# Experts' results added batch by batch inside the last attention's pipeline, with a wide router and another order of first tiles

## The chip, the cores and the metric

The kernel runs on one core of a Trainium2 chip. The metric is the device time of one execution in microseconds (us), lower is better. Engines are TensorE (PE; its weight loads are listed as PEld), VectorE (DVE), ScalarE (ACT), GpSimd (POOL) and SyncE (SP, which here only issues transfers).

## The reference

x is float32 [4, 1024, 256] and passes eight layers of the form x + tanh(g) * f(layernorm(x)). The change touches three of them and what lies between: the attention of level 2, the mixture of experts of level 2, the attention of level 3. Cut to these:

```
def _L2_xattn_ref(x_q, x_kv, attn_mask, key_padding_mask, Wq, Wk, Wv, Wo):    # 16 heads of 16, 77 keys
    scores = jnp.einsum('bhqd,bhkd->bhqk', q, k) / jnp.sqrt(jnp.float32(hd))
    scores = scores + attn_mask
    scores = jnp.where(key_padding_mask[:, None, None, :], -jnp.inf, scores)
    w = jax.nn.softmax(scores, axis=-1)
    return jnp.einsum('bhqk,bhkd->bhqd', w, v)....reshape(b, tq, d) @ Wo.T

def _L2_ffn_ref(x, Wr, br, W1, b1, W2, b2):                                   # 16 experts, 4096 tokens, top 2
    logits = (xt @ Wr + br) / TEMP
    w, idx = jax.lax.top_k(jax.nn.softmax(logits, axis=-1), TOP_K)
    w = w / jnp.clip(jnp.sum(w, axis=-1, keepdims=True), 1e-09)
    h = jax.nn.gelu(jnp.einsum('td,edh->teh', xt, W1) + b1, approximate=False)
    o = jnp.einsum('teh,eho->teo', h, W2) + b2
    y = xt + jnp.einsum('teo,te->to', o, comb)

def _L3_xattn_ref(query, key, value, mask, W_q, b_q, W_k, b_k, W_v, b_v, W_o, b_o):
    scores = jnp.einsum('bhqd,bhkd->bhqk', q, k) / jnp.sqrt(jnp.float32(D_K))
    scores = jnp.where(mask, scores, jnp.finfo(scores.dtype).min)
    return (softmax(scores) @ v)....reshape(b, -1, D_MODEL) @ W_o.T + b_o

x = x + jnp.tanh(g_xattn[2]) * _L2_xattn_ref(_layernorm(x), ctx, ctx, ...)
x = x + jnp.tanh(g_ffn[2]) * _L2_ffn_ref(_layernorm(x), ...)
x = x + jnp.tanh(g_xattn[3]) * _L3_xattn_ref(_layernorm(x), ctx, ctx, mask, ...)
x = x + jnp.tanh(g_ffn[3]) * _L3_ffn_ref(_layernorm(x), ...)
```

## The kernel before

x stays in SBUF as 32 tiles of 128 tokens by 256 (`all_x`); eight tiles are a batch (TB = 8). Eight stages follow one another with a barrier between them: attention and feed-forward of levels 0 to 3. A name such as `l3x_pr` is tile `pr` of the attention of level 3, `moe_` marks the expert stage, `l3f_` the last one. `all_stats` holds mean and variance of each tile, from which `norm_vector` (or `norm_range` for some tiles) computes `all_rstd` and `all_shift` in a chain of 19 small instructions at a stage's start.

The order of the work is written by hand for each engine. `unrolled(n, parts)` takes a list of (part, lead) and writes, for step s from minus the largest lead to n - 1, each part in the order of the list for tile s + lead. An engine works strictly in that order, and semaphores tie the engines together; the names in the list thus say what stands behind what.

**The attentions of levels 2 and 3** (`stage_mha`, l2x and l3x). Lead steps project keys and values, build `kbd` (keys by head, `first_keys`) and `vrow` (values, turned on TensorE from `vbd`: `first_values`). In the steady state step s does for VectorE: `scale_o(s)` (reciprocal L2173 of the softmax sums, and the scaled output), `norm(s+4)` (L190), `masked_scores(s+2)` (L2156), `shift(0)` and `shift(1)` of tile s+2 (maximum L2165 and subtraction L2167), between them `update(s)` (L2184, x gets its output, and its statistics L195), and `context` in some steps (value blocks of the next batch, L2098). ScalarE copies PSUM results (L2389, L2402, L2395, L2415) and computes the exponentials (L2407). GpSimd adds the output bias `brow` to x (L2210) and builds keys. TensorE turns, projects, scores (L2291), multiplies by values (L2322) and by the output matrix (L2336). `out_bias` computes the bias row from the value bias on TensorE and VectorE (L2138, L2139).

**The expert stage** (moe). The router, per tile: VectorE's norm (L190), two transposes (L2725), four recorded matmuls of the tile as stationary operand by `wr` of 16 columns (L2735), top two in groups of four tiles (`best`, L2555 to L2563), and a store of the normed tile to DRAM. Then comes the ranking on VectorE, then 79 tiles of sorted tokens pass through the experts' matrices, and their rows are scattered to `moe_results` in DRAM. At the end (the tail) SP loads these results (L2535, 16 transfers of 512 KB; k = 0 for the first choice and k = 1 for the second), ScalarE scales the first by its weight `tgw` (L2848), GpSimd adds it to x (L2714), VectorE adds the second (L2658), and computes the statistics of the new x (L195), 32 tiles each. A barrier follows, then the attention of level 3.

## Time and profile before

| | us |
|---|---|
| three runs | 1990.23, 1992.68, 1996.04; median 1992.68 |
| the profiled execution | 1990.66 |
| its span in the trace | 1988.7 |
| PE busy | 1665.2 (84%) |
| PEld busy | 1281.5 (64%) |
| DVE busy | 1147.6 (58%) |
| ACT busy | 886.7 (45%) |
| POOL busy | 321.3 (16%) |

The shares are averages over eight stages with different limits, so the stages are to be read one by one: each time in the rows is in us from the start of the span. "PEclk" is the clock that TensorE was granted as a part of full speed: 0.50 is 1.2 GHz, 1.00 is 2.4 GHz. In a timeline, what stands in brackets is how long the engine had been idle and what released it.

### The profile page before, as it was taken

What the parts mean: (1) busy time and instruction counts of PE and PEld (TensorE: products, weight loads), DVE (VectorE), ACT (ScalarE), POOL (GpSimd) and SP (SyncE); (2) the same over time, 40 slices, a digit from 0 to 9 for tenths busy, and PEclk for the clock granted to TensorE, in tenths of its full rate; (3) what the DMA queues carried; (4) which work ended last, traced back from release to release, by engine and by line L of the source; (5) the groups of instructions that cost most, each with busy time, mean ns of one, the idle gap of its engine ahead of it and who ended that gap; (6) DMA issues with size and microseconds to landing.
All of it is one profiled execution on the core that took longest, in us unless ns stands there. A gap on an engine that the chain in (4) does not pass through costs nothing. (4 is left out here: it accounts for less than half of the span.)

```text
span 1988.7 us, 30162 instructions
## 1 busy us (share of the span) xinstructions
PE 1665.2 (84%) x10213; PEld 1281.5 (64%) x10213; DVE 1147.6 (58%) x2495; ACT 886.7 (45%) x1809; POOL 321.3 (16%) x359
## 2 busy tenths in 40 slices
PE   6894678885789997789997669999953999969998
PEld 4452345555567665588886659999942888854446
DVE  5664567774445556789886653322246889852115
ACT  2333567664433221256663245555543566623223
POOL 0000000000000002211110055555552111001110
PEclk9897799998889998899998569999986999989999
DMA  5001000003000000100001912222252000010002
GB/s 150 1 1 43 0 0 1 1 0 114 1 1 1 1 1 9 29 1 1 2 2 53 389 54 73 73 70 73 73 163 67 1 1 1 1 46 0 1 0 85
DMA packets 64798, 78.80 MB, mean 40 GB/s; under 512 B 15131, under 2 KB 54607, under 8 KB 64271
## 3 DMA queue, kind: packets, MB, share of 16 engines
q1 hardware_dynamic: 46711, 49.20, 7.5%
q0 software_dynamic: 7584, 20.72, 3.2%
q10 hardware_dynamic: 10360, 7.01, 1.1%
q8 instruction: 85, 1.39, 0.3%
q14 instruction: 58, 0.48, 0.1%
HBM read 58.17 MB, written 18.74 MB: 39 GB/s over the span
## 5 line engine op out<-in xcount | busy, mean ns | idle before, releaser
L2778 PEld LDWEIGHTS moe_bank<-moe_xt,moe_w1e 128*128 128x128 f32 x1264 | 155.1, 194 | 5.8 <-DVE moe_xt L2636 1.9
L2778 PE MATMUL moe_bank<-moe_xt,moe_w1e 128*128 128x128 f32 x1264 | 155.8, 277 | 1.1 <-DVE moe_xt L2636 1.1
L2788 PE MATMUL moe_bank<-moe_w,moe_xin 128*128 x632 | 149.4, 380 | 0.0
L2839 ACT ACTIVATE moe_xin<-moe_bank,moe_b 128x128 f32<-128x128 f32 x316 | 90.5, 368 | 124.3 <-PE moe_bank L2778 124.2
L376 PE MATMUL l0f_hb<-l0f_xt,l0f_w 128*128 128x512 f32 x256 | 125.2, 620 | 5.6 <-DVE l0f_a L307 3.8
L1078 POOL TENSOR_TENSOR all_x<-all_x,l1f_bias 128x256 f32 x32 | 23.1, 724 | 648.1 <-DVE l1f_xn L190 648.1
L2788 PEld LDWEIGHTS moe_bank<-moe_w,moe_xin 128*128 128x128 f32 x632 | 114.1, 190 | 12.2
L195 DVE BATCH_NORM_STATS2 all_stats<-all_x 128x6 f32<-128x256 f32 (+1 forms) x256 | 104.1, 422 | 8.4
L2645 DVE TENSOR_TENSOR moe_y<-moe_bank,moe_b2r 128x256 f32<-128x256 f32 x79 | 33.6, 425 | 118.4 <-PE moe_bank L2788 118.4
L2705 POOL DMA_INDIRECT moe_results<-moe_y,moe_row x79 | 78.0, 988 | 125.2 <-DVE moe_y L2645 121.9
L2636 DVE COPY moe_xt<-moe_bank 128x256 f32<-128x256 f32 x79 | 33.6, 425 | 107.0 <-PE moe_bank L2766 107.0
L1892 PE MATMUL l3f_bank<-l3f_xt,l3f_wx 128*128 128x512 f32 x192 | 86.4, 600 | 0.0
L2830 ACT ACTIVATE moe_w1e<-moe_w 128x1024 f32 x79 | 83.5, 1058 | 3.7 <-issue 1.8
L2322 PE MATMUL l2x_o_bank<-l2x_vrow,l2x_pt 128*128 128x136 f32 (+1 forms) x640 | 82.3, 284 | 2.9 <-DVE l2x_brow L2139 2.9
L2322 PE MATMUL l3x_o_bank<-l3x_vrow,l3x_pt 128*128 128x136 f32 (+1 forms) x640 | 82.1, 284 | 2.9 <-DVE l3x_brow L2139 2.9
L1967 ACT ACTIVATE l3f_gate<-l3f_bank,l3f_bg 128x512 f32<-128x512 f32 x48 | 32.9, 687 | 115.1 <-PE l3f_bank L1900 105.4
L2700 POOL DMA_INDIRECT moe_xin<-moe_inputs,moe_token x79 | 76.8, 972 | 26.3 <-PE moe_bank L2766 21.9
L2322 PEld LDWEIGHTS l2x_o_bank<-l2x_vrow,l2x_pt 128*128 128x128 f32 (+1 forms) x640 | 78.1, 193 | 3.5 <-issue 3.1
L2322 PEld LDWEIGHTS l3x_o_bank<-l3x_vrow,l3x_pt 128*128 128x128 f32 (+1 forms) x640 | 77.8, 193 | 3.5 <-issue 3.1
L376 PEld LDWEIGHTS l0f_hb<-l0f_xt,l0f_w 128*128 128x128 f32 x256 | 46.5, 199 | 47.7 <-issue 46.7
L305 DVE SCALAR_TENSOR_TENSOR l0f_a<-l0f_hb,l0f_cw,l0f_a 128x1023 f32<-128x1023 f32 x32 | 41.0, 1283 | 61.2 <-ACT l0f_a L487 61.2
L1900 PE MATMUL l3f_bank<-l3f_ct,l3f_wc 128*128 128x512 f32 x144 | 63.8, 592 | 0.0
(468 smaller groups left out, 3796.7 us busy)
## 6 DMA issues: line engine op xcount, KB each, us to landing
moe_w<-in_L_ffn_W SPq DMA_DIRECT2D x32, 512.0 KB
moe_w<-moe_results SPq DMA_DIRECT2D x16, 512.0 KB, 8.9
all_x<-in_x SPq DMA_DIRECT2D x4, 1024.0 KB, 14.1
out_x<-all_x SPq DMA_DIRECT2D x8, 512.0 KB, 2.9
l0f_w<-in_L_ffn_w_T SPq DMA_DIRECT2D x2, 1024.0 KB
moe_inputs<-moe_xin ACTq DMA_DIRECT2D x16, 128.0 KB, 5.6
moe_inputs<-moe_w1e ACTq DMA_DIRECT2D x16, 128.0 KB, 5.2
moe_b2r<-in_L_ffn_b SPq DMA_DIRECT2D x1, 2048.0 KB, 11.6
```

Source lines behind the costliest of these rows:

```text
L195: return nc.vector.bn_stats(sh.stats[:, ds(t * 6, 6)], x_tile(sh, t))
L305: k.link(nc.vector.scalar_tensor_tensor(a[:, u, 1:S], h[:, 0:S - 1], cw[:, m, 0:1], a[:, u, 1:S], ALU.mult, ALU.add))
L376: ins = nc.tensor.matmul(hb[g % 2][:, half * 512:(half + 1) * 512], w1[:, d, m * P:(m + 1) * P], xt[:, b % 2, d, half * 512:(half + 1) * 5 ...
L1892: ins = nc.tensor.matmul(bank[3 * m + k][:, :], wx[:, k, c, m * P:(m + 1) * P], xt[:, c, b * S + j * G:b * S + (j + 1) * G], start=(c == 0 ...
L1900: ins = nc.tensor.matmul(bank[3 * m + k][:, :], wc[:, k, c, m * P:(m + 1) * P], ct[:, b % 2, c, j * G:(j + 1) * G], start=False, stop=(c = ...
L2322: ins = nc.tensor.matmul(o_bank[:, m * VW:(m + 1) * VW], pt[0:rows(i), u, n, j * P:(j + 1) * P], vrow[0:rows(i), ds((t // TB) * (DC * NV * ...
L2700: nc.gpsimd.indirect_dma_start(out=gathered(t), out_offset=None, in_=xnd, in_offset=bass.IndirectOffsetOnAxis(ap=token[:, t:t + 1], axis=0 ...
L2705: nc.gpsimd.indirect_dma_start(out=ys, out_offset=bass.IndirectOffsetOnAxis(ap=row[:, t:t + 1], axis=0), in_=y[:, u, :], in_offset=None).t ...
L2778: ins = nc.tensor.matmul(out, w1e[:, at:at + P], xt[:, u, c * P:(c + 1) * P], start=(c == 0), stop=(c == DC - 1))
L2788: ins = nc.tensor.matmul(bank[4 + u][:, 0:D], ht[:, u, c * P:(c + 1) * P], w2[:, ds(e * (HC * D) + c * D, D)], start=(c == 0), stop=(c == ...
L2830: nc.scalar.activation(w1e[:, u * DC * HID:(u + 1) * DC * HID], w1[:, ds(e * (DC * HID), DC * HID)], ACT.Copy).then_inc(s.w1e_ready, 1)
L2839: ins = nc.scalar.activation(ht[:, u, m * P:(m + 1) * P], bank[1 + u][:, m * P:(m + 1) * P], ACT.Gelu, bias=b1[:, ds(e * HC + m, 1)])
```

## The change

Four edits, in the order of the program:

1. In both attentions the parts are listed in another order: the first values go ahead of the masked scores, the bias row is computed two steps ahead instead of one, and TensorE does `out_bias` ahead of `first_values`. The bias transfers have semaphores of their own, and ScalarE does one small exponential ahead of all (`warm`).
2. The router works on four tiles at once: `wr` is the stationary operand, the transposed tokens are the moving one (512 columns), the 16 x 512 logits get their bias on ScalarE and are transposed back. Its work space lies in the space of the weights of experts 14 and 15, whose loads wait for it. Normed tiles are stored in pairs.
3. The tail of the expert stage is gone.
4. The attention of level 3 (`arriving=True`) does the tail's work: the first eight tiles before anything else on their engines, tiles 8 to 15 in pairs in the four lead steps, tiles 16 to 31 one a step in steps 0 to 15. The results pass through a ring of 24 tiles. When the eighth tile of a batch has arrived, `norm_range` computes its norm.

The diff, cut to its core:

```diff
 def stage_mha(...):
+        if arriving:
+            res = s.sb("res", [P, TOP, RING, D])
...
             def _(sp):
+                def results(q):
+                    if q * QT >= RING:
+                        sp.wait_ge(s.met, q * QT - RING + QT)
+                    for k in range(TOP):
+                        at = (k * T + q * QT) * P
+                        sp.dma_start(res[:, k, q * QT % RING:q * QT % RING + QT, :], ...).then_inc(res_loaded[k][q], 16)
...
             def _(dve):
-                c = norm_vector(nc, dve, sh, s)
+                def arrive(t):
+                    dve.wait_ge(s.summed, t + 1)
+                    dve.wait_ge(res_loaded[1][t // QT], 16)
+                    nc.vector.scalar_tensor_tensor(x_tile(sh, t), res[:, 1, t % RING, :], sh.tgw[:, 1, t:t + 1], x_tile(sh, t),
+                                                   ALU.mult, ALU.add).then_inc(s.arrived, 1)
+                    dve.wait_ge(s.arrived, t + 1)
+                    tile_stats(nc, sh, t).then_inc(s.met, 1)
+                    if t % TB == TB - 1:
+                        dve.wait_ge(s.met, t + 1)
+                        norm_range(nc, c, sh, t + 1 - TB, t + 1)
+                def arrivals(t, u):
+                    if t < 4:
+                        arrive(TB + 2 * t)
+                        arrive(TB + 2 * t + 1)
+                    elif t < 4 + 2 * TB:
+                        arrive(2 * TB + t - 4)
+                if arriving:
+                    for t in range(TB):
+                        arrive(t)
...
-                unrolled(T, [(scale_o, 0), (norm, 4), (first_keys, 3), (masked_scores, 2), (shift(0), 2), (update, 0), (shift(1), 2), (first_values, 2),
-                             (out_bias, 1), (context, 0)])
+                unrolled(T, [(scale_o, 0), (norm, 4), (first_keys, 3), (first_values, 2), (masked_scores, 2), (shift(0), 2), (update, 0), (shift(1), 2),
+                             (out_bias, 2), (context, 0), (arrivals, 4)])
             def _(pool):
+                def arrive(t):
+                    pool.wait_ge(s.scaled, t + 1)
+                    nc.gpsimd.tensor_tensor(x_tile(sh, t), x_tile(sh, t), res[:, 0, t % RING, :], ALU.add).then_inc(s.summed, 1)
-                unrolled(T, [(bias, 2), (keys, 0)])
+                unrolled(T, [(arrivals, 4), (bias, 2), (keys, 0)])
             def _(pe):
-                unrolled(T, [(turn, 3), (scores, 2), (turn_o, 0), (query, 3), (output, 0), (values_projection, 3), (first_values, 2), (out_bias, 2), (values, 1), (context, 0)])
+                unrolled(T, [(turn, 3), (scores, 2), (turn_o, 0), (query, 3), (output, 0), (values_projection, 3), (out_bias, 2), (first_values, 2), (values, 1), (context, 0)])
             def _(act):
+                nc.scalar.activation(warm[:, :], sh.gates[:, 0:1], ACT.Exp)
+                def arrive(t):
+                    act.wait_ge(res_loaded[0][t // QT], 16)
+                    at = res[:, 0, t % RING, :]
+                    nc.scalar.activation(at, at, ACT.Copy, scale=sh.tgw[:, 0, t:t + 1]).then_inc(s.scaled, 1)
-                unrolled(T, [(copy_x, 3), (copy_o, 0), (copy_q, 3), (values_projection, 3), (copy_p, 1), (exps(0), 2), (exps(1), 2), (first_values, 2), (context, 0)])
+                unrolled(T, [(copy_x, 3), (copy_o, 0), (copy_q, 3), (values_projection, 3), (copy_p, 1), (first_values, 2), (exps(0), 2), (exps(1), 2), (context, 0), (arrivals, 4)])
...
 def stage_l2_ffn(...):
                 for e in range(EXPERTS):
+                    if e == EXPERTS - 2:
+                        sp.wait_ge(s.lgt_ps, T // QT)
+                    if e == EXPERTS - 1:
+                        sp.wait_ge(s.lg_ps, T // QT)
...
-                for q in range(T // QT):
-                    for k in range(TOP):
-                        sp.dma_start(results[:, k, q * QT:(q + 1) * QT, :], ...)
...
-                unrolled(T, [(add, 1), (stats, 0)])
...
+                def logits(q, u):
+                    pe.wait_ge(s.xt_ready, 2 * q + 2)
                     for c in range(DC):
-                        ins = nc.tensor.transpose(bank[t % 4][:, c * P:(c + 1) * P], xn(t)[:, c * P:(c + 1) * P], sh.ident[:, :])
+                        ins = nc.tensor.matmul(bank[4 + u][0:EXPERTS, :], wr[:, c, :], xq[:, u, c, :], start=(c == 0), stop=(c == DC - 1))
+                def back(q, u):
+                    for j in range(QT):
+                        ins = nc.tensor.transpose(bank[6 + u][:, j * EXPERTS:(j + 1) * EXPERTS], lgt[:, u, j * P:(j + 1) * P],
+                                                  sh.ident[0:EXPERTS, 0:EXPERTS])
-                unrolled(T, [(front, 3), (back, 0)])
+                unrolled(T // QT, [(front, 2), (logits, 1), (back, 0)])
```

VectorE's program in one step of the steady part of the last attention (l3x), before:

```order
L2173 RECIPROCAL l3x_ri<-l3x_o_bank 128x16
L2176 TENSOR_TENSOR l3x_o<-l3x_o_bank,l3x_ri 128x256
L190 TENSOR_SCALAR l3x_xn<-all_x,all_rstd,all_shift 128x256
L2156 TENSOR_TENSOR l3x_pr<-l3x_score,l3x_mask_t 128x616 x2
L2165 TENSOR_REDUCE l3x_mx<-l3x_pr 128x8
L2167 TENSOR_TENSOR l3x_pr<-l3x_pr,l3x_mx 128x616
L2184 TENSOR_TENSOR all_x<-l3x_o_bank,all_x 128x256
L195 BN_STATS all_stats<-all_x 128x6
L2165 TENSOR_REDUCE l3x_mx<-l3x_pr 128x8
L2167 TENSOR_TENSOR l3x_pr<-l3x_pr,l3x_mx 128x616
L2173 RECIPROCAL l3x_ri<-l3x_o_bank 128x16
```

And the step with a value block after the change, L2223 standing for L2173 and so on:

```order
L2206 TENSOR_TENSOR l3x_pr<-l3x_score,l3x_mask_t 128x616 x2
L2215 TENSOR_REDUCE l3x_mx<-l3x_pr 128x8
L2217 TENSOR_TENSOR l3x_pr<-l3x_pr,l3x_mx 128x616
L2234 TENSOR_TENSOR all_x<-l3x_o_bank,all_x 128x256
L195 BN_STATS all_stats<-all_x 128x6
L2215 TENSOR_REDUCE l3x_mx<-l3x_pr 128x8
L2217 TENSOR_TENSOR l3x_pr<-l3x_pr,l3x_mx 128x616
L2143 TENSOR_TENSOR l3x_vbd<-l3x_vt,l3x_hm 128x616
L2110 SCALAR_TENSOR_TENSOR all_x<-l3x_res,all_tgw,all_x 128x256
L195 BN_STATS all_stats<-all_x 128x6
L2223 RECIPROCAL l3x_ri<-l3x_o_bank 128x16
```

Behind the second subtraction (L2217, and the value block in some steps) now stand the second result's add (L2110) and the statistics of the arriving tile, ahead of the next step's reciprocal.

ScalarE's program in one such step after the change, from one scaling to the next (L2497 are the two exponentials of tile s+2):

```order
L2424 ACTIVATE l3x_res<-l3x_res,all_tgw 128x256
L2477 ACTIVATE l3x_xt<-l3x_x_bank 128x256
L2492 ACTIVATE l3x_ot<-l3x_o_bank 128x256
L2485 ACTIVATE l3x_qt<-l3x_x_bank,l3x_bq 128x128 x2
L2505 ACTIVATE l3x_pt<-l3x_p_bank 128x512 x2
L2505 ACTIVATE l3x_pt<-l3x_p_bank 104x256
L2497 ACTIVATE l3x_pr<-l3x_pr 128x616 x2
L2424 ACTIVATE l3x_res<-l3x_res,all_tgw 128x256
```

The scaling of the arriving tile (L2424) stands behind both exponentials and ahead of the next step's copies.

TensorE's program in the router, before, its first tiles (x2 counts the matmuls as written, one for each half of the 256 channels):

```order
L2725 MATMUL moe_bank<-all_ident,moe_xin 128x128 x8
L2735 MATMUL moe_bank<-moe_wr,moe_xt 128x16 x2
L2725 MATMUL moe_bank<-all_ident,moe_xin 128x128 x2
L2735 MATMUL moe_bank<-moe_wr,moe_xt 128x16 x2
L2725 MATMUL moe_bank<-all_ident,moe_xin 128x128 x2
```

And after, its first quads of four tiles:

```order
L2799 MATMUL moe_bank<-all_ident,moe_xin 128x128 x16
L2807 MATMUL moe_bank<-moe_w,moe_wr 16x512 x2
L2799 MATMUL moe_bank<-all_ident,moe_w1e 128x128 x8
L2807 MATMUL moe_bank<-moe_w,moe_wr 16x512 x2
L2815 MATMUL moe_bank<-all_ident,moe_w 128x16 x4
L2799 MATMUL moe_bank<-all_ident,moe_w1e 128x128 x8
L2807 MATMUL moe_bank<-moe_w,moe_wr 16x512 x2
```

The 16-column matmuls with the tokens as stationary operand (L2735) are replaced by two of 512 columns with `wr` stationary (L2807), and four short transposes (L2815).

VectorE's program at the start of the attention of level 2, after the change, from the mask on:

```order
L2152 SCALAR_TENSOR_TENSOR l2x_mask_t<-l2x_keyrow,l2x_mraw 128x616
L2165 COPY l2x_bvb<-l2x_bv 128x256
L190 TENSOR_SCALAR l2x_xn<-all_x,all_rstd,all_shift 128x256
L2143 TENSOR_TENSOR l2x_vbd<-l2x_vt,l2x_hm 128x616 x2
L2206 TENSOR_TENSOR l2x_pr<-l2x_score,l2x_mask_t 128x616 x2
L2215 TENSOR_REDUCE l2x_mx<-l2x_pr 128x8
L2217 TENSOR_TENSOR l2x_pr<-l2x_pr,l2x_mx 128x616
L2215 TENSOR_REDUCE l2x_mx<-l2x_pr 128x8
L2217 TENSOR_TENSOR l2x_pr<-l2x_pr,l2x_mx 128x616
L2188 TENSOR_TENSOR l2x_brow<-l2x_o_bank,l2x_brow 128x256
L2189 TENSOR_SCALAR l2x_brow<-l2x_brow,all_gates 128x256
L190 TENSOR_SCALAR l2x_xn<-all_x,all_rstd,all_shift 128x256
```

The value blocks (L2143, before L2098) and the bias row (L2188 and L2189, before L2138 and L2139) stood before the change behind the first tile's and behind the second tile's subtractions.

## Rows read from the trace of the kernel before

**Rows 1.** Windows of the router, the tail and the last attention.

```profile
core 0: us, PE busy (x) PEld busy (x) DVE busy (x) ACT busy (x) POOL busy (x), PEclk, DMA share, GB/s
1083.00:1127.60 44.60, 38.02 (x192) 37.94 (x192) 24.64 (x155) 13.58 (x33) 1.94 (x10) 0.50 1.01 354
1471.80:1505.40 33.60, 0.00 (x0) 0.00 (x0) 28.07 (x64) 13.64 (x32) 27.34 (x32) 0.51 0.79 250
1544.00:1772.30 228.30, 210.60 (x1922) 187.54 (x1920) 195.69 (x345) 131.93 (x284) 27.51 (x34) 1.00 0.01 1
```

**Rows 2.** Timelines and tile view (ns min/median/max) of the tail.

```profile
1471.78 19.70 SPq L2535 DMA_DIRECT2D moe_w<-moe_results  x16
1475.70 1.70 ACT L2848 ACTIVATE moe_w<-moe_w,moe_tgw 128x256 f32<-128x256 f32 x4 [9.46 <-DMA moe_w<-moe_results]
L2714 POOL TENSOR_TENSOR all_x<-all_x,moe_w x32: 712/902/908, 1476.4 to 1502.8; 128x256 f32<-128x256 f32 x32
L2658 DVE SCALAR_TENSOR_TENSOR all_x<-moe_w,moe_tgw,all_x x32: 462/604/939, 1477.3 to 1504.3; 128x256 f32<-128x256 f32 x32
L195 DVE BATCH_NORM_STATS2 all_stats<-all_x x32: 403/414/416, 1478.9 to 1505.0; 128x6 f32<-128x256 f32 x32
```

**Rows 3.** Timeline of VectorE at the start of the last attention.

```profile
1509.18 0.22 DVE L146 TENSOR_TENSOR all_var<-all_stats 128x32 f32<-128x32 f32 x1 [3.79 <-PEq L107]
...
1513.04 0.19 DVE L153 SCALAR_TENSOR_TENSOR all_shift<-all_mean,all_rstd 128x32 f32<-128x32 f32 x1
1515.62 0.25 DVE L2093 TENSOR_SCALAR l3x_bk<-l3x_bk 128x2 f32<-128x2 f32 x1 [2.39 <-DMA l3x_brow<-in_L_xattn_b_o]
...
1543.94 0.26 DVE L2173 RECIPROCAL l3x_ri<-l3x_o_bank 128x16 f32<-128x16 f32 x1 [4.37 <-PE l3x_o_bank L2322]
```

**Rows 4.** Timelines of VectorE and ScalarE in steps 1 to 16.

```profile
1551.21 0.26 DVE L2173 RECIPROCAL l3x_ri<-l3x_o_bank 128x16 f32<-128x16 f32 x1 [0.69 <-PE l3x_o_bank L2322]
1556.83 0.80 DVE L2167 TENSOR_TENSOR l3x_pr<-l3x_pr,l3x_mx 128x616 f32<-128x616 f32 x1
1557.66 0.72 ACT L2407 ACTIVATE l3x_pr<-l3x_pr 128x616 f32<-128x616 f32 x1 [0.71 <-DVE l3x_pr L2167]
1565.88 0.69 ACT L2365 ACTIVATE l3x_vrow<-l3x_p_bank,all_gates 128x512 f32<-128x512 f32 x1 [0.38 <-PE l3x_p_bank L2232]
1660.08 0.26 DVE L2173 RECIPROCAL l3x_ri<-l3x_o_bank 128x16 f32<-128x16 f32 x1 [0.69 <-PE l3x_o_bank L2322]
```

**Rows 5.** Timeline of VectorE at the router's start and end.

```profile
1087.63 2.67 DVE L190 TENSOR_SCALAR moe_xin<-all_x,all_rstd,all_shift 128x256 f32<-128x256 f32 x8
1127.66 0.22 DVE L2568 TENSOR_TENSOR moe_dv<-moe_y 128x32 f32<-128x32 f32 x1
```

**Rows 6.** Timelines of TensorE, at half clock (first) and at full clock.

```profile
1088.19 1.94 PE L2725 MATMUL moe_bank<-all_ident,moe_xin 128*128 128x128 f32 x8 [7.12 <-DVE moe_xin L190]
1046.04 1.04 PE L2307 MATMUL l2x_p_bank<-all_ident,l2x_pr 128*128 128x128 f32 x8
1798.22 5.32 PE L1892 MATMUL l3f_bank<-l3f_xt,l3f_wx 128*128 128x512 f32 x12
1040.61 2.51 PE L2322 MATMUL l2x_o_bank<-l2x_vrow,l2x_pt 128*128 128x136 f32 x20
```

**Rows 7.** Windows of the last stage's start, columns as in rows 1.

```profile
1792.00:1793.00 1.00, 1.00 (x3) 0.48 (x3) 0.00 (x0) 0.59 (x2) 0.00 (x0) 0.50 0.00 0
1793.00:1794.00 1.00, 1.00 (x4) 0.46 (x3) 0.00 (x0) 0.00 (x0) 0.00 (x0) 0.87 0.07 16
```

**Rows 8.** Timelines of VectorE and TensorE at the start of the attention of level 2.

```profile
833.35 1.51 DVE L2156 TENSOR_TENSOR l2x_pr<-l2x_score,l2x_mask_t 128x616 f32<-128x616 f32 x2 [2.27 <-PE l2x_score L2291]
850.06 0.35 DVE L2139 TENSOR_SCALAR l2x_brow<-l2x_brow,all_gates 128x256 f32<-128x256 f32 x1
850.67 4.22 PE L2322 MATMUL l2x_o_bank<-l2x_vrow,l2x_pt 128*128 128x136 f32 x20 [2.92 <-DVE l2x_brow L2139]
854.93 0.26 DVE L2173 RECIPROCAL l2x_ri<-l2x_o_bank 128x16 f32<-128x16 f32 x1 [4.52 <-PE l2x_o_bank L2322]
```

175 lines of the change are left out of this document (109 added, 66 removed).

## Prediction

> **What bounds the kernel now.** The profiled execution took 1990.66 us: 1988.7 us of span and some 2.0 around it. It lies 2.0 below the median of the runs shown, 1992.68, so the sum is made against 1990.66, and a distance of 2 is noise. I read the windows by stage first, then the timelines of the four places that the change touches.
>
> The windows show three different limits [rows 1]. In the router TensorE is busy 38.02 of 44.60 us at half clock, its weight loads 37.94. In the tail of the expert stage TensorE does nothing: the transfers (DMA share 0.79), GpSimd (27.34) and VectorE (28.07 of 33.60) share the time. In the steady part of the last attention VectorE has 195.69 of 228.30, TensorE 210.60, ScalarE 131.93.
>
> **Tail: removed.** It begins with the first load of results at 1471.78 [rows 2]. The next stage's VectorE starts at 1509.18, after 3.79 idle across the barrier [rows 3]; the end of the tail is thus 1505.39. Without the tail the stage starts at 1471.78 + 3.7 = 1475.5 instead of 1509.1: **−33.6**. None of its work is gone: 32 scalings, 32 GpSimd adds, 32 VectorE adds and 32 statistics come back in the last attention, with the same 16 loads of 512 KB, now issued by SP of that stage.
>
> **Start of the last attention.** Before, VectorE computes the norm of all tiles from 1509.18 to 1513.2 (19 small instructions, 4.1 us), waits 2.39 for the bias and scales bk at 1515.62 [rows 3]. After, eight tiles must arrive first. The first result needed 3.9 us from issue to ScalarE's first scaling (1471.78 to 1475.70) [rows 2]. Now the two weight matrices (0.5 MB) are ahead of it on SP, and the ScalarE queue loads beside it, so I put the first k=0 block at 6.5 to 7 and the k=1 block at 8.3 us after the start. Then eight tiles pass at about GpSimd's pace of 0.9 each (0.902 together, 0.712 alone [rows 2]): start + 16. The norm of these eight takes 4.1 as before, since its instructions are bound by their fixed cost. bk is scaled at start + 20.1 instead of + 6.5: +13.6.
>
> From bk to the first reciprocal it was 28.3 us (1515.62 to 1543.94 [rows 3]). After, tiles 8 to 15 arrive in pairs in the four lead steps, and on every engine stand in program order among the key, value and mask work: 8 tiles at 0.98 = 7.8, another norm 4.1, VectorE's own work 15.2, and the waits that remain of the old ones 7.9: 35.1, or +6.8. Both together: **+20.4**, the first reciprocal at start + 55.2 instead of + 34.8.
>
> **Steady steps 0 to 15: the largest term.** The order on VectorE puts the arrival of tile 16+s at the end of step s, behind both shifts of tile s+2. On ScalarE the scaling of tile 16+s stands behind both exponentials of tile s+2, the second of which waits for the very shift that VectorE has just ended. So what comes in is a chain in which VectorE waits: shift, exp, scaling, GpSimd's add, VectorE's add, statistics. VectorE can't go on with the reciprocal of the next step in that time, since it stands in the queue behind.
>
> Worked out from one step [rows 4]: reciprocal at 1551.21, shift from 1556.83 for 0.80: the shift ends 6.42 after the reciprocal. The exponential starts at 1557.66 and takes 0.72, so it ends 0.76 after the shift. The scaling adds 0.43 (four took 1.70 [rows 2]): 1.2. GpSimd's add takes 0.71 to 0.90: 2.0. VectorE's add 0.46 to 0.60 and the statistics 0.41 [rows 2]: 3.2. A step is 6.42 + 3.2 = 9.6 (bounds 9.3 and 9.9) instead of 7.11. The old idle of 0.69 before the reciprocal is used up in this. Sixteen steps: 153.6. In steps 7 and 15 a batch is complete and its norm takes 4.1 each, 8.1. In the six steps with value copies for the next batch (ScalarE L2365, 0.69, and TensorE's transposes ahead of it [rows 4]) these stand ahead of the scaling too: 1.3 each, 7.8. Together 169.5, against 116.1 before (reciprocals 0 and 16: 1543.94 and 1660.08 [rows 3, 4]): **+53.4**. Steps 16 to 31 and the last stage stay as they are. GpSimd's bias adds and SP's waits for free ring slots cost nothing: GpSimd is busy 27.51 of 228.30 there [rows 1], and SP loads the next results some ten tiles before their use.
>
> So the last attention with the tail comes to −33.6 + 20.4 + 53.4 = **+40.2**.
>
> **Router: wide.** Before, a tile costs two transposes and four 16-column matmuls of which each loads 128x128 weights: 192 matmul records in all, at clock 0.50; from 1087.63 to 1127.66 it is 40.0 us [rows 1, 5]. After, four tiles take 8 transposes, 2 matmuls of 16x512 and 4 short transposes back. At half clock 8 transposes take 1.94 (at 1088.19), at full clock 1.04 (at 1046.04) [rows 6]. The profile records a float matmul as two (four matmuls a tile were written as two), so the wide ones are four records of 512 columns; in the last stage twelve such took 5.32 at full clock [rows 6], 0.43 each, and I take double at half: 1.7 or 3.4. With 0.5 or 0.8 for the short ones it is 3.2 or 6.1 a quad. VectorE needs 2.66 a quad (4 x 0.34, eight norms took 2.67 [rows 5], and 1.3 for the top two, an estimate from the quads of before), so TensorE still sets the pace. Does the clock rise? In the last stage it was 0.50 in the first us of 512-column matmuls, after transposes, and 0.87 in the second [rows 7]. I take half clock for the first third (to about 1095.7) and full clock after: the last top two near 1119.7, **−7.9**. After the router VectorE alone sets the time of the ranking, so all of it passes on. The waits of the weight loads for experts 14 and 15, which lie where the router now has its work space, cost nothing: their turn on SP comes at 1129, the router is done by 1120. Bounds: −14 if warm throughout (8 x 3.2 = 26 for 40.0), +9.9 if cold throughout (8 x 6.1 = 49 and one top two).
>
> The Trainium skill ("TensorE: Matmul & The Clock Gate", Part 4: PE-mode transpose) says that transposes don't count as work for the clock; the trace agrees as far as it goes (TensorE full for 38 us at 0.50 with two transposes in six instructions), and were the 512-column matmuls too few between them, this sum would have +9.9 in place of −7.9.
>
> **The other attention's start.** Before: scores masked from 833.35, the value blocks only behind both subtractions, the bias row from 850.06, and the first values matmuls wait 2.92 for it, run 4.22 at a low clock until the first reciprocal at 854.93 [rows 8]. After, the value blocks (two of 0.75, 0.45 of it in the idle before) go ahead of the mask: 834.4. Mask and two rounds of maximum and subtraction take 4.5 (833.35 to the blocks' old place), the bias row 0.8: 839.7. TensorE meanwhile turns the second and third tile and the weights, about 4 us: the values matmuls start at 843.8 without waiting for the bias row and, at full clock, take 2.5, as twenty such do at 1040.61 [rows 6], the reciprocal at 846.4. Gain 8.5, or 6.8 if they take 4.22: **−8.0**. In the last attention the same reordering is in the 35.1 above, and worth little there, since the arrivals set the pace. The early exponential that loads ScalarE's table, and the split of the bias loads, I count at nothing: ScalarE waits for bk longer than either takes. The barrier is also at zero: its 3.79 [rows 3] may shrink or grow by 2 with the semaphores that the stages now own.
>
> **Sum.** −8.0 − 7.9 + 40.2 = +24.3: 1990.66 + 24.3 = **2015.0 us**.
>
> **Rivals.** (B) The arrivals fit into VectorE's slack: if the scalings ran ahead, so that VectorE found its tile summed, a step would cost only its own 0.9 less the idle 0.69, some 0.25, or 4 in all, with 8.1 for the norms. Sum −33.6 + 20.4 + 4 + 8.1 − 15.9 = −17.0: **1974**, faster. It decides whether ScalarE's scaling waits for the same step's exponentials; the order says so. (C) TensorE's clock falls in the longer steps, where it has some 2 us idle in 9.6: behind an idle stretch of 2.92 the values matmuls took 4.22 instead of 2.5 us [rows 8]. Another 1.7 a step in some 12 steps: **2035**. (D) The router stays cold, the wide form then costs more than it replaces, +9.9 for −7.9: +17.8, **2033**. (E) GpSimd and VectorE exclude each other on a port: were VectorE's add to wait each step for a GpSimd bias add that began just before it (0.71), +11, **2026**. The rows speak against it: both adds together had a pitch of 0.87 in the tail, below 0.60 + 0.41 + 0.902 [rows 2]. The Trainium skill ("SBUF — State Buffer", SBUF: two separate sides) calls that pair an exclusive lock; the rows show only that each gets longer beside the other.
>
> **Chances and range.** My case 0.62; B 0.13, C 0.11, D 0.09, E 0.05. 0.3% (6 us) is about what a measurement of this kernel can tell from no change. The likeliest case's own range is 2005 to 2025 (0.3 a step either way is 5, the start 3, the router 4). The range holds it, E, C, D and half the way to B: 1990 to 2042, leaving out B and the worse sums of C with D. Faster is B, 0.13; from the lower tail of my case and of E I put 0.05 within 0.3%; the rest, 0.82, is slower.
>
> **What would show it.** The last attention begins near 1460 (1475.5 less the two gains), the first reciprocal 55 us later; steps of 9.6 between reciprocals for 16 steps, VectorE's add L2110 idle ahead of it some 1.5 to 2 us with GpSimd as releaser, then steps of 7.1. The router's later quads at clock 1.00 with 3.2 us each. B would be right if L2110 never waited; C if the windows of steps 0 to 15 showed a clock below 0.9; D if the router's windows stayed at 0.50. The prediction is wrong above all if the arrival chain is hidden by work that I count ahead of it.

## The result and the profile after

The changed kernel takes 2034.45 us (median of four runs, 2032.01 to 2039.05) against 1992.28 us before; the ratio is 1.0212, with a 95% interval of 1.0188 to 1.0237. It is slower by 42 us. The forecast was 2015 with a range of 1990 to 2042.

The profiled execution took 2035.65 us, 45.0 more than that of before. The table sets the stages side by side. A stage here lasts from its own first transfer to that of the next stage, so the barrier ahead of the next stage is in it.

| stage | before | after | difference | forecast |
|---|---|---|---|---|
| attention and feed-forward of level 0 | 473.4 | 472.9 | −0.5 | 0 |
| attention of level 1 (not touched) | 292.3 | 299.2 | +6.9 | 0 |
| feed-forward of level 1 (not touched) | 53.8 | 53.8 | 0 | 0 |
| attention of level 2 | 262.4 | 253.9 | −8.6 | −8.0 |
| experts, with the tail before | 426.0 | 386.6 | −39.3 | −41.5 |
| attention of level 3 | 263.2 | 349.7 | +86.5 | +73.8 |
| last feed-forward | 216.4 | 216.4 | 0 | 0 |

The timelines of the changed kernel show where these stages begin (columns as ahead of the prediction):

```profile
773.37 0.38 SPq L1033 DMA_DIRECT2D l1f_w<-in_L_ffn_weight_T  x1
827.21 0.38 SPq L2081 DMA_DIRECT2D l2x_wk<-in_L_xattn_Wk_T  x1
1081.06 0.37 SPq L2610 DMA_DIRECT2D moe_wr<-in_L_ffn_Wr  x1
1467.69 0.37 SPq L2081 DMA_DIRECT2D l3x_wk<-in_L_xattn_W_k_T  x1
1817.35 0.37 SPq L1780 DMA_DIRECT2D l3f_wx<-in_L_ffn_wf_T  x1
```

**The attention of level 2**, timelines of VectorE and TensorE at its start, which answer to [rows 8]:

```profile
839.19 1.51 DVE L2143 TENSOR_TENSOR l2x_vbd<-l2x_vt,l2x_hm 128x616 f32<-128x616 f32 x2 [1.48 <-ACT l2x_vt L2462]
845.56 0.35 DVE L2189 TENSOR_SCALAR l2x_brow<-l2x_brow,all_gates 128x256 f32<-128x256 f32 x1
849.32 3.29 PE L2388 MATMUL l2x_o_bank<-l2x_vrow,l2x_pt 128*128 128x136 f32 x20
852.64 0.26 DVE L2223 RECIPROCAL l2x_ri<-l2x_o_bank 128x16 f32<-128x16 f32 x1 [1.56 <-PE l2x_o_bank L2388]
```

The bias row is ready long before the values matmuls, which wait for nothing and take 3.29 instead of 4.22. From the stage's start to the first reciprocal it is 25.4 us instead of 34.2.

**The router**, windows, TensorE and the end on VectorE, which answer to [rows 1, 5]:

```profile
1085.50:1090.00 4.50, 3.60 (x17) 3.32 (x18) 4.48 (x14) 1.79 (x3) 0.00 (x0) 0.51 1.08 374
1090.00:1095.00 5.00, 5.00 (x22) 1.77 (x21) 0.78 (x3) 2.63 (x5) 0.00 (x0) 1.00 1.07 377
```

```profile
1094.97 1.09 PE L2799 MATMUL moe_bank<-all_ident,moe_w1e 128*128 128x128 f32 x8
1095.99 1.89 PE L2807 MATMUL moe_bank<-moe_w,moe_wr 128*16 128x512 f32 x4
1097.82 0.42 PE L2815 MATMUL moe_bank<-all_ident,moe_w 16*128 16x16 f32 x4
```

```profile
1115.90 0.21 DVE L2656 TENSOR_TENSOR moe_dv<-moe_y 128x32 f32<-128x32 f32 x1
```

TensorE is at full clock from 1090 on, a quad of four tiles costs 3.2 us (1.09 + 1.89 + 0.42, overlapped), and the top two end 34.8 us after the stage's start instead of 44.5 (1127.66 less 1083.18).

**The attention of level 3.** First its start on VectorE, to be read against [rows 3]: the first arrival, bk behind eight arrivals and a norm, and the first reciprocal, 56.4 us after the stage's start instead of 34.8.

```profile
1478.37 0.88 DVE L2110 SCALAR_TENSOR_TENSOR all_x<-l3x_res,all_tgw,all_x 128x256 f32<-128x256 f32 x1 [19.07 <-POOL all_x L2246]
1489.36 0.17 DVE L2139 TENSOR_SCALAR l3x_bk<-l3x_bk 128x2 f32<-128x2 f32 x1
1524.10 0.26 DVE L2223 RECIPROCAL l3x_ri<-l3x_o_bank 128x16 f32<-128x16 f32 x1
```

Then the end of one steady step, on VectorE, ScalarE and GpSimd:

```profile
1540.73 0.80 DVE L2217 TENSOR_TENSOR l3x_pr<-l3x_pr,l3x_mx 128x616 f32<-128x616 f32 x1
1541.45 0.79 DVE L2143 TENSOR_TENSOR l3x_vbd<-l3x_vt,l3x_hm 128x616 f32<-128x616 f32 x1
1543.51 0.93 DVE L2110 SCALAR_TENSOR_TENSOR all_x<-l3x_res,all_tgw,all_x 128x256 f32<-128x256 f32 x1 [1.27 <-POOL all_x L2246]
1544.47 0.43 DVE L195 BATCH_NORM_STATS2 all_stats<-all_x 128x6 f32<-128x256 f32 x1
1544.82 0.24 DVE L2223 RECIPROCAL l3x_ri<-l3x_o_bank 128x16 f32<-128x16 f32 x1
```

```profile
1541.56 0.72 ACT L2497 ACTIVATE l3x_pr<-l3x_pr 128x616 f32<-128x616 f32 x1 [0.68 <-DVE l3x_pr L2217]
1542.18 0.49 ACT L2424 ACTIVATE l3x_res<-l3x_res,all_tgw 128x256 f32<-128x256 f32 x1
```

```profile
1542.76 0.72 POOL L2246 TENSOR_TENSOR all_x<-all_x,l3x_res 128x256 f32<-128x256 f32 x1 [8.18 <-ACT l3x_res L2424]
1543.44 0.72 POOL L2276 TENSOR_TENSOR all_x<-all_x,l3x_brow 128x256 f32<-128x256 f32 x1
```

This is the chain: shift (ends 1541.53), exponential (1541.56), scaling (1542.18), GpSimd's add (1542.76), VectorE's add (1543.51), statistics, reciprocal (1544.82). GpSimd had been idle for 8.18 us. From the shift's end to the reciprocal it is 3.29 us. The value block (L2143), which VectorE has in steps 1, 2, 9 and 10, lies inside the wait. Over the sixteen steps VectorE waited 39.1 us for GpSimd's add, 1.3 to 4.1 at a time, and its own add took 0.93 each time.

Last, windows from one reciprocal to the next (columns as in [rows 1]): steps 0, 1, 3, 5, 6, 7 and 14, and the second step behind the arrivals.

```profile
1524.10:1535.24 11.14, 9.32 (x62) 8.24 (x62) 7.54 (x14) 4.54 (x10) 1.41 (x2) 0.73 0.00 0
1535.24:1544.82 9.58, 6.75 (x62) 5.99 (x62) 8.13 (x16) 4.47 (x10) 1.40 (x2) 1.00 0.01 3
...
1555.46:1567.31 11.85, 8.79 (x66) 7.57 (x66) 7.82 (x15) 5.05 (x11) 2.06 (x3) 0.86 0.00 1
...
1579.15:1588.74 9.59, 6.01 (x46) 5.42 (x46) 7.44 (x15) 4.47 (x10) 2.07 (x3) 1.00 0.01 3
1588.74:1599.16 10.42, 7.50 (x78) 6.60 (x78) 7.52 (x15) 4.47 (x10) 2.10 (x3) 1.00 0.01 2
1599.16:1612.45 13.29, 6.80 (x62) 6.00 (x62) 10.52 (x33) 4.48 (x10) 1.41 (x2) 0.99 0.00 1
...
1676.53:1689.08 12.55, 10.54 (x78) 9.18 (x78) 7.62 (x15) 4.49 (x10) 2.10 (x3) 0.73 0.00 1
...
1711.84:1718.96 7.12, 6.72 (x64) 6.00 (x62) 6.96 (x13) 4.14 (x9) 1.92 (x2) 1.00 0.00 0
```

A plain step takes 9.58 at full clock, 7.12 when the arrivals are over. Where the granted clock is 0.73 the plain step takes 11.14. The clock was below 0.90 in seven of the sixteen steps (0, 3, 4, 8, 12, 13, 14), and in the step behind the sixteenth, which took 8.92. Steps 2, 3, 4, 10, 11 and 12 have ScalarE's value copies in them; those of them at full clock (2, 10 and 11) take 10.65. Step 6 has none and is long at full clock, 10.42. Timelines of TensorE and GpSimd show why:

```profile
1589.58 0.81 PE L2357 MATMUL l3x_score<-l3x_kbd,l3x_qt 32*128 32x154 f32 x16 [3.26 <-POOL l3x_kbd L2075]
```

```profile
1586.67 0.72 POOL L2246 TENSOR_TENSOR all_x<-all_x,l3x_res 128x256 f32<-128x256 f32 x1 [8.18 <-ACT l3x_res L2424]
1587.35 0.72 POOL L2276 TENSOR_TENSOR all_x<-all_x,l3x_brow 128x256 f32<-128x256 f32 x1
1588.03 1.40 POOL L2075 TENSOR_TENSOR l3x_kbd<-l3x_kt,l3x_hm 128x616 f32<-128x616 f32 x1
```

The key block for the next batch (L2075) stands behind the arrival's add on GpSimd, which waited 8.18 for the scaling, and the scores of that batch's first tile wait 3.26 for it.

### The profile page after: what moved, and what is told of

Same layout as the page of the kernel before. It is cut to its first block and busy times, and to the rows that moved or that the text cites. A ratio compares the mean times of both kernels' runs of the same rounds, so it can differ in the third digit from the quotient of the medians.

```text
span 2033.7 us, 30048 instructions
## 1 busy us (share of the span) xinstructions
PE 1677.9 (83%) x10149; PEld 1274.1 (63%) x10149; DVE 1163.8 (57%) x2552; ACT 885.7 (44%) x1803; POOL 318.8 (16%) x359
## 6 DMA issues: line engine op xcount, KB each, us to landing
all_x<-in_x SPq DMA_DIRECT2D x4, 1024.0 KB, 13.8
moe_b2r<-in_L_ffn_b SPq DMA_DIRECT2D x1, 2048.0 KB, 13.8
```

## The experiments

Two theories stand against each other. The **chain**: the scaling stands behind the exponentials, so the arrival is in series with VectorE's shift. The **work**: VectorE's own added operations, and GpSimd's beside them, are what cost. All kernels start from the changed one, except where the text says otherwise. Times of single runs have no interval; their stage times are read from the traces. "Before" ran beside them at 1994.6, 1994.3 and 1993.8 us in the three groups, seven times in each; the changed kernel was not run again in them, so differences to its 2034.45 carry some 2 us of doubt.

| kernel | us (runs) | level 3: start to reciprocal 0 | reciprocals 0 to 16 | 16 to 31 | whole stage |
|---|---|---|---|---|---|
| before | 1992.3 | 34.8 | 116.1 | 107.3 | 263.2 |
| changed | 2034.5 (4) | 56.4 | 178.8 | 109.4 | 349.7 |
| no arrivals | 1965.6 (4) | 25.2 | 116.0 | 107.6 | 253.6, tail 35.4 more |
| scaling first | 1977.0 (4) | 50.0 | 134.3 | 109.1 | 298.5 |
| VectorE only | 1986.8 (1) | 54.2 | 134.8 | 109.6 | 303.6 |
| two scalings | 2050.1 (1) | 57.9 | 195.9 | 109.5 | 368.5 |
| bias first | 2035.5 (1) | 56.6 | 185.6 | 109.1 | 356.4 |
| GpSimd adds both | 1976.9 (4) | 49.3 | 133.1 | 107.2 | 295.0 |
| and early keys | 1978.7 (4) | 51.9 | 133.7 | 109.6 | 300.6 |
| router only | 1984.6 (1) | 34.5 | 116.0 | 107.3 | 262.7, tail 32.8 more |
| bias late | 2025.8 (1) | 56.2 | 172.8 | 108.9 | 342.9 |
| filled idle | 2026.1 (1) | 56.2 | 175.4 | 109.5 | 346.1 |
| keys first | 2027.6 (1) | 55.8 | 176.9 | 108.8 | 346.6 |
| all at the start | 1973.2 (4) | 64.1 | 116.0 | 107.6 | 292.8 |

(The tail with its barrier is the length of the expert stage less the 383.8 that it has without one. In other kernels without a tail it has some 386.6, so a tail is known to 3 us only.)

### No arrivals

```
-              [...], masked=True, arriving=True)
+              [...], masked=True)
... and the tail of the expert stage as before
```

> The changed kernel with its fourth edit undone: the tail of the expert stage is back, the attention of level 3 starts as before, the wide router and the new order of first tiles stay. If the arrivals are the whole loss, the two other edits keep what the trace shows of them: the attention of level 2 253.9 us instead of 262.4 (-8.6), the router 9.7 us shorter, 2.4 given back at the second and third expert tile. Time 1975 to 1978, ratio to before 0.992. The attention of level 1, which no edit touches, took 299.2 us in the profiled run of the changed kernel and 292.3 before: if this comes with the memory layout (tgw is allocated earlier now) it stays at 299 here and the time is near 1983; if it is scatter between executions it can be either. A rival, that the other two edits cost time as well (semaphores, split loads), gives 1990 or more.

It took 1965.55 us, a ratio of 0.9847 (0.9823 to 0.9872): better than expected, by some 10. The expectation had left out what the new order does to the attention of level 3 itself: 253.6 us instead of 263.2, as in level 2. So the two other edits are worth 29 us, and the arrivals cost 69 (2034.45 less 1965.55; 71 if each is held against the "before" run beside it), not 42. The untouched attention of level 1 took 297.2 us here; over all executions it lay between 292.1 and 299.2, with 292.1 for "scaling first" and 298.8 for "VectorE only", which share the layout of memory. So the rival of a layout effect falls. Scatter between executions is the reading that is left: executions of "before" alone range from 1990 to 1999 us. No kernel was profiled twice, so it isn't shown directly.

### Scaling first

```
-  unrolled(T, [(copy_x, 3), ..., (exps(0), 2), (exps(1), 2), (context, 0), (arrivals, 4)])   # ScalarE
+  unrolled(T, [(arrivals, 4), (copy_x, 3), ..., (exps(0), 2), (exps(1), 2), (context, 0)])
```

> One word moved: on ScalarE the scaling of the arriving tile is the first part of a step instead of the last. Same work on every engine. Theory (the chain shift, exponential, scaling, GpSimd add, VectorE add is in series because the scaling stands behind the exponentials): VectorE finds the tile summed, its wait at L2110 of 1.3 to 2.3 us a step goes, steps between reciprocals fall from 9.58 (10.6 with value blocks) to 7.3 (8.4), TensorE stays at full clock, 16 steps take some 131 instead of 179; with the lead steps some 7 less: 1980 to 1986. Rival (VectorE's own added work and its contention with GpSimd set the cost): steps stay at 9 or above, time above 2025.

1977.04 us, a ratio of 0.9907 (0.9883 to 0.9930): with the same work on every engine, one moved word takes 57 us away and turns the loss into a gain. The timeline of VectorE at the end of its step 4:

```profile
1549.88 0.80 DVE L2217 TENSOR_TENSOR l3x_pr<-l3x_pr,l3x_mx 128x616 f32<-128x616 f32 x1
1550.59 0.48 DVE L2110 SCALAR_TENSOR_TENSOR all_x<-l3x_res,all_tgw,all_x 128x256 f32<-128x256 f32 x1
1551.11 0.43 DVE L195 BATCH_NORM_STATS2 all_stats<-all_x 128x6 f32<-128x256 f32 x1
1551.73 0.26 DVE L2223 RECIPROCAL l3x_ri<-l3x_o_bank 128x16 f32<-128x16 f32 x1 [0.19 <-PE l3x_o_bank L2388]
```

The add follows the shift at once and takes 0.48. Between its reciprocals the steps with VectorE's value block take 8.06, the others 7.4 to 7.7 at full clock; 16 steps take 134.3 (expected 131). In the sixteen steps VectorE never waits ahead of L2110. Two steps are long, 0 and 8 with 9.33 each at clock 0.70 and 0.66, behind 4.5 and 4.7 us in which TensorE stood idle for the norms: that is the cost that the expectation lacked. The large loss is the chain.

### VectorE only

```
 def arrive(t):                                   # VectorE; ScalarE and GpSimd have no arrivals
+    nc.vector.scalar_tensor_tensor(x_tile(sh, t), res[:, 0, ...], sh.tgw[:, 0, ...], x_tile(sh, t), ALU.mult, ALU.add).then_inc(s.summed, 1)
     dve.wait_ge(s.summed, t + 1)
     nc.vector.scalar_tensor_tensor(x_tile(sh, t), res[:, 1, ...], ...)
```

> VectorE makes both additions itself, each with its scale (two fused operations instead of one), ScalarE and GpSimd have no part in the arrivals. More work on VectorE, no chain. Theory of the chain: a step costs 6.42 + 0.5 + 0.5 + 0.43 = 7.9 instead of 9.58, context steps 8.9; 16 steps some 139 instead of 179; the first eight tiles some 4 us more than now; total 1995 to 2005. Rival (VectorE's work sets the cost): steps of 10 or more, above 2040.

1986.78 us. VectorE has more to do and the kernel is 48 us faster than the changed one: steps of 7.59 to 8.43 at full clock (the two with a norm 11.3, step 0 8.79 at clock 0.74), 134.8 for the sixteen, somewhat below the expected 139. The theory of the work falls.

### Two scalings

```
     nc.scalar.activation(at, at, ACT.Copy, scale=sh.tgw[:, 0, t:t + 1]).then_inc(s.scaled_once, 1)
+    act.wait_ge(s.scaled_once, t + 1)
+    nc.scalar.activation(at, at, ACT.Copy, scale=1.0).then_inc(s.scaled, 1)
```

> A second scaling by 1.0 behind the first, of every arriving tile (nothing in the result changes): the chain gets 0.43 to 0.5 us longer on an engine that is idle. Theory of the chain: every one of the 16 steps grows by 0.45, the pairs in the lead steps by 0.9 each, 8 to 12 us in all: 2043 to 2048 against 2034. Rival (VectorE's work or the port): no change, within 3 us.

2050.07 us, more than expected. Steps 1, 7, 8 and 15 grew by 0.45 to 0.48, as forecast, ten others by 0.9 to 2.8, and only steps 0 and 14, which had run at 0.73, did not grow. Its windows of steps 1 and 2:

```profile
1531.87:1541.90 10.03, 6.75 (x62) 5.99 (x62) 8.13 (x15) 4.91 (x11) 1.40 (x2) 1.00 0.01 2
1541.90:1554.50 12.60, 8.69 (x66) 7.80 (x66) 8.23 (x15) 5.47 (x12) 1.40 (x2) 0.86 0.00 0
```

9.58 became 10.03 (+0.45), while step 2 went from 10.65 at clock 1.00 to 12.60 at 0.86. Over the sixteen steps the clock was 0.81, against 0.90 in the changed kernel, and they took 17.1 us more, where the added scalings make 7.2. So a longer wait costs twice: itself, and through TensorE's clock.

### Bias first, and bias late

```
-  unrolled(T, [(arrivals, 4), (bias, 2), (keys, 0)])     # GpSimd, bias first
+  unrolled(T, [(bias, 2), (arrivals, 4), (keys, 0)])
```

> The changed kernel with GpSimd's two parts swapped: the bias add of tile s+2 stands ahead of the arrival's add instead of behind it. In the trace of the changed kernel VectorE's add L2110 takes 0.93 whenever the bias add runs beside it and 0.47 to 0.49 when GpSimd is idle. If that is contention between the two engines, L2110 takes 0.48 here and a step 9.13 instead of 9.58, the 16 steps 7 to 11 us less (171 or below for 178.8). Rival (0.93 comes from the wait itself or the operation): L2110 stays at 0.93 and steps at 9.58.

2035.51 us, and L2110 stayed at 0.93: a miss, because the edit didn't do what it was for. In its timeline GpSimd's arrival add starts at 1537.25, the next bias add at 1537.93 and VectorE's add at 1538.01; the next step's bias add was free to run and came directly behind. So the overlap was still there, and the run doesn't separate the two. It does show a longer add. In four steps GpSimd's key block came directly behind the arrival's add, and VectorE's add beside it took 1.42; timelines of VectorE and GpSimd in step 3:

```profile
1560.96 1.42 DVE L2110 SCALAR_TENSOR_TENSOR all_x<-l3x_res,all_tgw,all_x 128x256 f32<-128x256 f32 x1 [2.66 <-POOL all_x L2246]
```

```profile
1560.88 1.21 POOL L2075 TENSOR_TENSOR l3x_kbd<-l3x_kt,l3x_hm 128x616 f32<-128x616 f32 x1
```

The longer GpSimd's operation, the longer the add beside it: 0.93 beside 0.72, 1.42 beside 1.21. The rest asks for a real separation:

```
     pool.wait_ge(s.xn_ready, ev(t))                      # GpSimd, bias late
+    if arriving and t < 2 * TB + 2:
+        pool.wait_ge(s.met, TB + 2 * t + 6 if t < 2 else 2 * TB + t - 1)
```

> The swap of two GpSimd parts did not take the overlap away: the next bias add still ran right behind the arrival's add, and L2110 stayed at 0.93. Here GpSimd's bias add waits until VectorE has taken the statistics of the arriving tile, so that nothing runs on GpSimd beside L2110. If 0.93 is contention, L2110 takes 0.48 in the steps and a step at full clock 9.12 instead of 9.58, a context step 10.2 instead of 10.65. Rival (L2110 is slow after a wait): 0.93 and 9.58 stay.

2025.81 us. The timelines of VectorE and of GpSimd in step 1:

```profile
1540.30 0.48 DVE L2110 SCALAR_TENSOR_TENSOR all_x<-l3x_res,all_tgw,all_x 128x256 f32<-128x256 f32 x1 [1.27 <-POOL all_x L2246]
```

```profile
1539.54 0.72 POOL L2246 TENSOR_TENSOR all_x<-all_x,l3x_res 128x256 f32<-128x256 f32 x1 [6.65 <-ACT l3x_res L2426]
1541.39 0.72 POOL L2278 TENSOR_TENSOR all_x<-all_x,l3x_brow 128x256 f32<-128x256 f32 x1 [1.12 <-DVE all_stats L195]
```

The same wait of 1.27 ahead of it, but now 0.48 instead of 0.93, and the step takes 9.22 instead of 9.58. The contention is shown, and its price: 0.45 on the operation, 0.36 on the step, some 6 us of the 69. Most of the difference of 0.09 is the next step's norm (L190), which takes 0.48 instead of 0.40 beside the late bias add. Steps 6 and 14 grew, to 13.18 and 12.87: there GpSimd's key block stands behind the late bias add. Step 15 grew by 0.4, at a clock of 0.89 instead of 0.93.

### Keys first

```
-  unrolled(T, [(arrivals, 4), (bias, 2), (keys, 0)])     # GpSimd
+  unrolled(T, [(keys, 0), (arrivals, 4), (bias, 2)])
```

> The changed kernel with GpSimd's key blocks for the next batch ahead of the arrival's add instead of behind it and the bias add. In the trace of the changed kernel TensorE's scores of the next batch's first tile wait 3.26 us for such a block (L2075), which starts at 1588.03, late in step 5, behind GpSimd's add of that step's arrival. If that is what made step 6 10.42 instead of 9.58 at full clock and step 14 12.55 at clock 0.73, then here the scores don't wait for GpSimd, step 6 takes 9.6, step 14 9.6 (or some 11.1 if the clock is low for another reason), the sixteen steps 175 to 176 instead of 178.8 unless the clock falls elsewhere. Rival (these two steps are long by the clock alone): both stay above 10.4.

2027.56 us ("before" beside it took 1997.5). Windows of steps 5, 6, 7 and 14:

```profile
1573.03:1583.28 10.25, 8.22 (x62) 7.32 (x62) 7.51 (x14) 4.46 (x10) 2.10 (x3) 0.83 0.01 2
1583.28:1592.86 9.58, 6.75 (x62) 5.99 (x62) 7.42 (x14) 4.47 (x10) 1.40 (x2) 1.00 0.01 2
1592.86:1607.02 14.16, 8.40 (x62) 7.32 (x62) 10.61 (x34) 4.46 (x10) 1.41 (x2) 0.78 0.00 1
...
1671.87:1681.45 9.58, 6.75 (x62) 5.99 (x62) 7.42 (x14) 4.47 (x10) 1.40 (x2) 1.00 0.01 2
```

Steps 6 and 14 both take 9.58: the place in GpSimd's queue was the cause of theirs. Part of it came back through the clock elsewhere (steps 5, 7, 10, 13 and 15 were slower than in the changed kernel), and the sixteen steps took 176.9, near the expected 175 to 176.

### GpSimd adds both, and early keys

```
 # ScalarE scales res[:, 1] too, GpSimd adds it, from tile 8 on
+    pool.wait_ge(s.scaled1, t - TB + 1)
+    nc.gpsimd.tensor_tensor(x_tile(sh, t), x_tile(sh, t), res[:, 1, t % RING, :], ALU.add).then_inc(s.summed1, 1)
 # VectorE: statistics alone; the scaling is first in the step
```

> Scaling first as in the run before, and from tile 8 on ScalarE scales both results and GpSimd adds both; VectorE only takes the statistics. VectorE's work falls by 0.48 for each of 24 tiles. Theory (with the chain gone VectorE's own work is the bound): lead steps -4, steps 7.1 instead of 7.4 to 7.7, 16 steps 126 instead of 134: 1964 to 1968. Rival (GpSimd's adds, 2.2 us a step now, block VectorE's operations with two operands in SBUF by up to their own length): nothing gained, 1975 to 1985.

1976.85 us, the same as "scaling first": the rival of this run holds. VectorE's work fell, but the steps without ScalarE's value copies take 7.0 to 7.66 (step 8, at clock 0.80, 8.67), and those with them (3, 4, 5 and 11, 12, 13) 8.03 to 8.40, where 7.1 was expected and "before" has 7.33 to 7.55. In the first group the norm (L190) takes 0.53 to 0.79 beside GpSimd's adds in six of the seven steps, instead of 0.40. In the second it takes 0.40, and VectorE waits for TensorE's results instead (0.72 and 1.10 ahead of the reciprocals at 1541.34 and 1549.63). TensorE there waits 0.52 for ScalarE's copy of the turned tile, which stands behind the value copy and both scalings; in "scaling first", with one scaling, it does not wait there. That the second scaling is the cause is argued from these rows, and no run tries it.

> The last one, and VectorE scales bk and builds the first key blocks (1.5 us) while it waits for the first results, ScalarE copies the keys ahead of the arrivals. VectorE waited 10.2 us there, so the blocks are free: 1.5 to 3 us less than the last one. Rival: the key projection ends later than the first results come, and nothing is gained.

```
+    # VectorE, ahead of the first arrival: bk scaled, key_block(0, 0), key_block(0, 1)
+    # ScalarE: the copies of the keys ahead of its arrivals
```

1978.72 us: no gain. The first reciprocal came 51.9 us after the stage's start instead of 49.3. VectorE's first add started 10.0 us after the stage's start instead of 8.7, right behind the second key block. The rival of this run holds: ScalarE had copied the keys only 8.0 us after the stage's start, where in the last kernel it scaled the first result at 6.8.

### Router only

The kernel before with the wide router alone.

> The kernel before with the wide router alone. From the router's start to the top two's end 34.8 us instead of 44.4 (-9.65). In the changed kernel 2.4 of it were given back at the second and third expert tile (4.73 and 4.14 instead of 2.79 and 3.73 between VectorE's copies). If the router's larger stores and later weights cause that, it is here too: the expert stage 418.5 to 419.5 instead of 426; if it came from anything else, 416.5.

The expert stage took 416.6 us instead of 426.0, so the router's gain of 9.4 is kept in full, and the 2.4 us that the second and third expert tile cost in the profiled run of the changed kernel do not come from it. Over all kernels without a tail that stage took either 383.7 to 383.9 or 386.5 to 386.9 us, and both lengths occur with the same router: this too is most likely scatter between executions. The time of 1984.58 is 9.7 below "before".

### Filled idle

```
+    def fill(t, u):                                      # TensorE, ahead of turn_o
+        if arriving and t < 2 * TB:
+            for _ in range(7):
+                nc.tensor.matmul(p_bank[0][:, 0:P], sh.ident[:, :], sh.ident[:, :], start=True, stop=True)
```

> The changed kernel with seven 128x128 float matmuls of the identity (nobody reads them) in each of steps 0 to 15 in TensorE's idle stretch ahead of the output's transposes, some 1.9 us at full clock. If steps over 9.6 (10.65 with value blocks) come from a TensorE clock that fell in the idle stretches, the clock stays at 1.00, all plain steps take 9.58 and context steps 10.65, steps 7 and 15 13.3 to 13.8, the 16 steps 168 to 170 instead of 178.8, in spite of more work. Rival (the long steps have another cause, such as contention): they stay, or grow by the added matmuls.

2026.14 us, less by 8 with more work. Windows of steps 3, 4, 6 and 14:

```profile
1549.35:1560.00 10.65, 8.95 (x80) 8.07 (x80) 7.82 (x16) 5.15 (x11) 2.07 (x3) 1.00 0.01 2
1560.00:1570.37 10.37, 8.73 (x78) 7.84 (x78) 7.43 (x14) 5.09 (x12) 2.10 (x3) 1.00 0.00 0
...
1579.95:1592.81 12.86, 11.62 (x100) 10.79 (x101) 7.62 (x15) 4.46 (x10) 2.11 (x3) 0.87 0.01 1
...
1676.59:1687.81 11.22, 10.40 (x103) 9.23 (x102) 7.48 (x14) 5.59 (x13) 2.21 (x4) 1.00 0.01 2
```

Steps 3, 4, 12 and 13 went to clock 1.00 and to 10.65, 10.37, 10.38 and 9.59 (before the filling 11.85, 11.84, 11.67 and 10.29). Step 14 (the last window) went from 0.73 to 1.00 and from 12.54 to 11.22. Steps 0 and 8 stayed at 0.72 and 0.70: ahead of them TensorE stands idle longer, for the norms. Step 6 got worse, from 10.42 at clock 1.00 to 12.86 at 0.87. In steps 6 and 14 the scores wait 3.25 for the key block, the filling stands behind them, and its 1.83 come on top. So the sixteen steps took 175.4 us instead of the expected 168 to 170. The clock is shown as the cause of the long steps 4, 12 and 13, which were below 0.90 in the changed kernel, in "bias first" and in "keys first" alike and at 1.00 here (and in the shorter steps of "bias late"). For step 3 the proof is weaker: it ran at 1.00 without filling in two of these runs.

### All at the start

```
-    for t in range(TB):                                  # on VectorE, GpSimd and ScalarE, ahead of the pipeline
+    for t in range(T):
         arrive(t)
... no arrivals in the pipelines, one norm_range(0, T)
```

> All 32 tiles arrive before the pipeline starts instead of batch by batch within it, with one norm chain of 4.1 us instead of four; the tail is so to say moved behind the barrier, beside the weight loads. bk is scaled at 8 to 10 + 32 x 0.86 + 4.1 = 40 us after the stage's start, the first reciprocal 19 to 20 us later as in the kernel without arrivals (25.2 less 6), 16 steps take 116: the stage 288 against 349.7, total 1966 to 1972. If the idle of VectorE in the pipeline were worth something (spreading the arrivals pays as such), this would be slower than the version with the scaling first, 1977. If the transfers are the bound (8 MB in some 30 us), 3 to 6 us more.

1973.19 us, a ratio of 0.9891 (0.9875 to 0.9908). The pipeline is back at 116.0 us for sixteen steps; the first reciprocal comes at 64.1 instead of the expected 59 to 60. VectorE waits 9.8 us for the first result and then never again: the 32 arrivals take it 29.3, the norm 4.1, and the rest to the reciprocal 20.8, where the expectation had 8 to 10, 27.5, 4.1 and 19 to 20. So the transfers are not the bound behind the first result. Against the best of the spread versions, 1977 (ratio 0.9907), it can't be told apart: the intervals overlap, though its stage is 2 to 6 us shorter in the traces (292.8 against 295.0 and 298.5). Spreading the arrivals over the pipeline bought nothing here, even without the chain. Of all versions the tail before the barrier with the two other edits is the fastest, 1965.6.

## Why the prediction was right in its sign and 19 us short

**Steady steps.** The step that it called the largest term held. A plain step at full clock took 9.58 where 9.6 was forecast, with the links as named, though not in their sizes: the shift ended 6.29 after the reciprocal (forecast 6.42), and the rest took 3.29 (forecast 3.2). In that rest, VectorE's add took 0.93, where the term had 0.46 to 0.60. That the sum came out all the same is in part luck: the sizes that the prediction lists for the rest (0.76, 0.43, 0.71 to 0.90, 0.46 to 0.60, 0.41) add up to 2.8 to 3.1, not 3.2, and what it had too much made room for a contention that it had ruled out. With the contention taken away ("bias late") the step is 9.22. The steps with a norm took 13.3 and 13.8 (forecast 13.65).

**The term that was mis-sized** is the sum of the sixteen steps: 178.8 instead of 169.5. The prediction let the mechanism C (TensorE's clock falls in the longer steps) stand as a rival that holds or doesn't, at 1.7 a step in twelve steps. It held in part. Seven steps ran below clock 0.90. Each against the same step at 1.00 (steps 4, 12 and 13 from the filled idle) was longer by 1.56, 1.2, 1.5, 1.7, 1.3, 0.7 and 2.1, 10.0 us in all. The filled idle shows this cause for steps 4, 12 and 13 and supports it for 3 and 14; for 0 and 8 it rests on the clock in their windows. The two scalings show it from the other side. A second loss was not thought of: GpSimd's key block behind the arrival's add, 0.84 in each of steps 6 and 14, 1.7 in all, which "keys first" shows. The prediction said that GpSimd's other work costs nothing since that engine is idle most of the time. That was the failed step: it was idle in front of a wait, and what stood behind it was late. The value steps gave 1.9 back (0.97 each instead of 1.3), the plain and norm steps 0.4: 169.5 + 10.0 + 1.7 − 1.9 − 0.4 = 178.9. The step behind the sixteenth added 1.8 more, which no term had.

The profiled pair lies 20.7 above the forecast of 2015.0. The sixteen steps and the one behind them make 11.1 of that, level 1's attention 6.9, the expert tiles 2.4, the barrier 1.9, the last attention's start 1.2, and the router, level 2 and level 0 give 2.8 back. That the median, 2034.45, fell on the 2035 of rival C is chance: the clock cost 10.0 us in the sixteen steps, not 20.

**The start of the last attention** measured 21.6 (forecast 20.4): bk 21.7 us after the start instead of 20.1, from there to the reciprocal 34.7 (forecast 35.1).

**The tail** left as forecast, with a barrier that took 1.9 more: from the issue of the last scatter (1459.58) to the next stage (1467.69) it is 8.11, where before it was 2.44 to the first load of results and 3.74 over the barrier. The prediction had put the change at zero with 2 either way.

**The router** brought −9.6 (forecast −7.9), the clock rising 8.9 us into the stage instead of 12.5. The rival D fell: of 16 recorded matmuls of a quad 12 are transposes, and it ran at 1.00. The rule of the Trainium skill ("TensorE: Matmul & The Clock Gate", Part 4: PE-mode transpose) that transposes don't count is neither borne out nor refuted by this: the matmuls between them are 512 columns wide, and no run here tries transposes alone.

**The other attention's start** brought −8.7 (forecast −8.0). That the same reordering would be worth little in the last attention was not tried in the version with arrivals. Without them it brings 9.6.

**Rival E** was given 0.05, with the argument that the rows spoke against it. This step failed. In the tail 31 of VectorE's 32 adds ran beside a GpSimd add, most of them started 0.58 into it and took 0.60, the two that started 0.24 into it 0.75 and 0.94, and only the last one, alone, 0.46. At that pitch of 0.87 they came late in GpSimd's add, so the row that spoke against E says nothing of a start right behind it. The contention was real. It came to 0.36 a step, not 0.71. The Trainium skill ("SBUF — State Buffer", SBUF: two separate sides) says the loser fully blocks. The trace agrees: VectorE's add started 0.07 after GpSimd's bias add of 0.72 and ended 0.28 after it. Over all traces 292 such adds started while a GpSimd operation ran, 0.04 to 0.80 us into it, and 288 of them ended 0.28 after it, whether they took 0.47 or 1.42 (three of the other four had the next GpSimd add in between as well); the 126 that met no GpSimd operation took 0.46 to 0.49. A shared rate would make the end depend on how much of the two overlaps. So 0.28 of the 0.48 remain when GpSimd is done, and 0.20 have passed during the wait. (The profile's spans on GpSimd are rough; the constant difference is what the reading rests on.)

**Rival B** is, in effect, the version with the scaling first: its price was 1974, and that run took 1977. The number is close because two misses cancel: the first reciprocal came at 50.0 instead of 55.2, and the sixteen steps took 134.3 instead of 128.2. The deciding point was the one named, the place of the scaling in ScalarE's queue.

The 6.9 in level 1's attention and the 2.4 in the expert tiles are, as far as the other traces tell, no effect of the change: kernels with the same code there show both lengths. The medians, 42 apart, hold some of it as well, and how much can't be told from these runs.

## What to carry to other kernels

Before work is moved into a pipeline, write down for each engine what its new instruction stands behind. A short helper at the end of an idle engine's step, behind something that waits for the bound engine, puts its whole length in series with that engine. Moved to the head of the step, it left steps of 7.4 to 8.1 at full clock where there had been 9.6 to 10.65. The same goes for its own queue: GpSimd was busy for 29 of 179 us, and still delayed what stood behind its wait. When a wait is put into a pipeline that keeps TensorE busy, price the clock too: here a wait of 2.4 us a step (39.1 in sixteen) cost another 0.6 in the mean. And before work is spread over a pipeline, compare it with the idle time of the engine that bounds it: VectorE had 0.69 in 7.11, less than the 0.9 that an arrival takes, and the spread versions came out no faster than the one with all arrivals at the start.

## What the runs showed of the hardware

- A fused VectorE add of two tiles in SBUF (128x256) takes 0.48 us alone and 0.93 when a GpSimd add of such tiles (0.72) starts just before it. With nothing on GpSimd beside it, it was 0.48 again at the same place behind the same wait. In 288 of 292 overlaps over all traces it ended 0.28 us after the GpSimd operation beside which it started, at whatever point of it that was; beside a key block of 1.21 it took 1.42.
- TensorE's clock was 0.71 to 0.86 in seven of the sixteen steps of the changed kernel. Idle stretches of 3.0 to 3.1 us went with it in steps 3, 4, 12 and 13 and did not in steps 5 and 11 (1.00); ahead of steps 0 and 8 the engine had been idle for 8.5 and 6.1. With seven added matmuls of 128x128 in the idle stretch (1.83 us) it was 1.00 in five of the seven, and 0.87 in step 6, which had been at 1.00.
- With 512-column matmuls between the transposes the router's clock went from 0.51 to 1.00 in the next window of 5 us, where in the kernel before 38 us of 16-column matmuls and transposes had left it at 0.50.
- Stages with the same code differ between the traces: level 1's attention took 292.1 to 299.2 us over fourteen of them, the expert stage without a tail 383.7 to 383.9 or 386.5 to 386.9.
